# A small feature network's 16 relu units: from selector matmuls on TensorE to per-partition scale and bias on ScalarE and VectorE

## The diff under test

The features s of both sequences go into one tile sf of 128 rows (64 features each). For each of the 16 units ScalarE computes relu(w1 * sf + b1) over 128 rows and 512 tokens with that unit's weight and bias per row, into one of two buffers; VectorE multiplies by w2 and adds to unit_sum. These sixteen steps stand in one block: on ScalarE ahead of normed_hidden(0, 0), on VectorE ahead of hidden_low_parts(0, 0). Two copies then put the halves of unit_sum into the last rows of the down projection. The selector, its load (512 KB), the selector matmuls, their bank turns and the sums on TensorE are gone. The weights w1, b1, w2 are loaded by 20 DMAs that pick single elements, and b2 by two; they are waited for with the other last loads.

```diff
-        w1 = sb("w1", [P, NR])
-        b1 = sb("b1", [P, NR])
-        w2 = sb("w2", [P, NR, MG])
+        w1 = sb("w1", [P, INNER])
+        b1 = sb("b1", [P, INNER])
+        w2 = sb("w2", [P, INNER])
...
-        ssp = [sb(f"ssp{b}", [P, T], F32R) for b in range(BATCH)]
+        sf = sb("sf", [P, T])
+        hk = sb("hk", [P, 2, T])
+        unit_sum = sb("unit_sum", [P, T])
...
+        def by_unit(packed):
+            return bass.AP(tensor=packed.tensor, offset=0, ap=[[1, NR], [INNER * NR, P // INNER], [NR, INNER]])
+
+        def by_unit_group(packed, r):
+            row = NR * MG
+            return bass.AP(tensor=packed.tensor, offset=r * MG + P // INNER * (r % PAIRS),
+                           ap=[[INNER * row + 1, P // INNER], [row, INNER]])
...
-        last_loads = [(sel_raw, sel), (n2[:], norm2), (dsk[:], d_skip), (w1[:], w1c), (b1[:], b1c), (b2[M:P], b2c),
-                      (boutb[:], bout), (cmask[:], causal), (w2[:], w2c),
-                      (wo[:], wo_t.rearrange("(k p) n -> p k n", p=P)), (wd[:], wd_t.rearrange("(k p) n -> p k n", p=P))]
+        unit_loads, per = [], P // INNER
+        for half in range(BATCH):
+            at = M * half
+            unit_loads += [(b2[at:at + M], b2c)]
+            unit_loads += [(tile[at:at + M], by_unit(packed)) for tile, packed in ((w1, w1c), (b1, b1c))]
+            unit_loads += [(w2[at + per * r:at + per * (r + 1)], by_unit_group(w2c, r)) for r in range(NR)]
+        last_loads = [(n2[:], norm2), (dsk[:], d_skip), 
+                      (boutb[:], bout), (cmask[:], causal),
+                      (wo[:], wo_t.rearrange("(k p) n -> p k n", p=P)), (wd[:], wd_t.rearrange("(k p) n -> p k n", p=P)), *unit_loads]
...
-            def hidden_units(b, r):
-                g, p = divmod(r, PAIRS)
-                ps = wait_filled(eng, f"h{r}", b)
-                if p > 0:
-                    eng.wait_ge(ev["hk_used"][b], p)
-                elif b > 0:
-                    wait_filled(eng, "gsum", b - 1)
-                else:
-                    eng.wait_ge(ev["gu_lo"], KC)
-                drains(act(hk[:, g], ps[:], ACT.Relu, bias=b1[:, r:r + 1], scale=w1[:, r:r + 1]), f"h{r}", b)
-
-            def feature_sums(b):
-                ps = wait_filled(eng, "gsum", b)
-                drains(act(ff_last[b][M:P], ps[M:P, :], ACT.Identity, bias=b2[M:P]), "gsum", b)
+            def unit(r):
+
+                if r == 0:
+                    eng.wait_ge(ev["load_last"], all_last)
+                    for b in range(BATCH):
+                        wait_drained(eng, "s", b)
+                elif r > 1:
+                    eng.wait_ge(ev["unit_added"], r - 1)
+                act(hk[:, r % 2], sf[:], ACT.Relu, bias=b1[:, r:r + 1], scale=w1[:, r:r + 1]).then_inc(ev["unit_ready"], 1)
+
+            def unit_outputs(b):
+                eng.wait_ge(ev["unit_added"], INNER)
+                act(ff_last[b][M:P], unit_sum[M * b:M * (b + 1)], ACT.Copy).then_inc(ev["units_done"][b], 1)
...
-            def split_s(b):
+            def features(b):
                 eng.wait_ge(ev["load_late"], all_late)
                 ps = wait_filled(eng, "s", b)
-                act(ssp[b][:], ps[:], ACT.Identity, bias=binb[:]).then_inc(ev["shi_done"][b], 1)
+                rows = slice(M * b, M * (b + 1))
+                drains(act(sf[rows], ps[rows, :], ACT.Identity, bias=binb[rows]), "s", b)
...
             hidden_squares(0, 0)
-            feature_sums(0)
-            hidden_units(1, 4)
-            hidden_units(1, 0)
             source_by_step(1, 0)
             hidden_squares(0, 1)
-            hidden_units(1, 1)
-            hidden_units(1, 5)
-            hidden_units(1, 6)
+            unit(0)
+            unit(1)
...
+            unit(15)
+            unit_outputs(0)
+            unit_outputs(1)
             normed_hidden(0, 0)
             normed_hidden(0, 1)
...
-            def split_s(b):
-
-                ps = wait_filled(eng, "s", b)
-                eng.wait_ge(ev["shi_done"][b], 1)
-                drains(stt(ssp[b][M:P], ps[M:P, :], binb[M:P], ssp[b][M:P].bitcast(F32), ALU.add, ALU.subtract), "s", b)
+            def add_unit(r):
+
+                if r == 0:
+                    eng.wait_ge(ev["load_last"], all_last)
+                else:
+                    eng.wait_ge(ev["unit_added"], r)
+                eng.wait_ge(ev["unit_ready"], r + 1)
+                before = b2[:].broadcast_to([P, T]) if r == 0 else unit_sum[:]
+                stt(unit_sum[:], hk[:, r % 2], w2[:, r:r + 1], before, ALU.mult, ALU.add).then_inc(ev["unit_added"], 1)
...
             hidden_norm(0)
             decayed_state(1, 1)
+            add_unit(0)
+            add_unit(1)
...
+            add_unit(15)
             hidden_low_parts(0, 0)
             hidden_low_parts(0, 1)
...
-            def hidden_units(b, r):
-
-                wait_drained(eng, "s", b)
-                eng.wait_ge(ev["wsel"], 1)
-                ps = wait_free(eng, f"h{r}", b)
-                fills(mm(ps[:], selr[:, r], ssp[b][:], start=True, stop=True), f"h{r}", b)
-
-            def feature_sums(b, p):
-                if p == 0:
-                    wait_free(eng, "gsum", b)
-                wait_drained(eng, f"h{p}", b)
-                wait_drained(eng, f"h{p + PAIRS}", b)
-                for g in range(2):
-                    ins = mm(bank[BANK_OF["gsum", b][0]][M + MG * g:M + MG * (g + 1), :], w2[:, p + PAIRS * g], hk[:, g],
-                             start=(p == 0), stop=(p == PAIRS - 1))
-                if p == PAIRS - 1:
-                    fills(ins, "gsum", b)
-                else:
-                    ins.then_inc(ev["hk_used"][b], 1)
...
-                        wait_drained(eng, "gsum", b)
+                        eng.wait_ge(ev["units_done"][b], 1)
```

More of the change, by code:

```diff
@@ L132, in program @@
         spread = sb("spread", [NBC, 2, P], F32R)
-        selr = sb("selr", [P, NR, P], F32R)
         omega = sb("omega", [P, 1])
@@ L158, in program @@
         xnT = halves
-        hk = halves
         wgu_raw = rows3[:].rearrange("p k n -> p (k n)")[:, 0:KC * WG].rearrange("p (k n) -> p k n", k=KC)
@@ L202, in program @@
         SE = V[:, :, 0:W]
-        sel_raw = S[:].rearrange("p c w t -> p (c w t)").rearrange("p (r q) -> p r q", q=P)
         carry_sum, carry_bias = small("carry_sum", NT - 1), small("carry_bias", NT - 1)
@@ L237, in program @@
         once = """load_head load_rest load_late load_last load_gu sfk_clear spread_ready consts kernel_clear
-            sums_clear load_small prep_act wi_hi wi_lo wsel gu_scaled gu_hi gu_lo vec_chain pool_chain
+            sums_clear load_small prep_act wi_hi wi_lo unit_ready unit_added gu_scaled gu_hi gu_lo vec_chain pool_chain
             act_chain""".split()
@@ L242, in program @@
             sx_done read_done zs_done feat_done sf_ready tf_in yg_done hss_done hr_done hn_done hx_done
-            ss_done gs_last shi_done hk_used stored xt_free angle_step carry_done decays_in z_decayed
+            ss_done gs_last units_done stored xt_free angle_step carry_done decays_in z_decayed
             sums_done od_done bc_high bc_low tap_BC tap_u0 tap_u1 tap_u2 tap_u3""".split()
@@ L319, in load @@
                 for dst, src in pairs:
-                    eng.dma_start(dst, src).then_inc(signal, 16)
+                    eng.dma_start(dst, src, allow_slow_non_contiguous=(dst, src) in unit_loads).then_inc(signal, 16)
             def load_x(b):
@@ L587, in constants @@
                 eng.wait_ge(ev["prep_act"], 3)
-            def selector():
-                eng.wait_ge(ev["load_last"], all_last)
-                act(selr[:], sel_raw, ACT.Copy).then_inc(ev["wsel"], 1)
             def scale_gate_up(k):
@@ L810, in _ @@
             gate_input(0, 3)
-            split_s(0)
+            features(0)
             feature_inputs(1, 0)
@@ L816, in _ @@
             inputs(1, 1)
-            selector()
             trig(0)
             tap(0, "u3")
-            split_s(1)
+            features(1)
             table("log")
@@ L859, in _ @@
             state_exponentials(1)
-            hidden_units(0, 0)
             tokens(0, 3)
-            hidden_units(0, 4)
-            hidden_units(0, 1)
-            hidden_units(0, 5)
             table("silu")
             silu_u(1)
[L867 to L870, removed]
             tokens(1, 0)
@@ L873, in _ @@
             hidden_squares(0, 0)
-            feature_sums(0)
-            hidden_units(1, 4)
-            hidden_units(1, 0)
             source_by_step(1, 0)
             hidden_squares(0, 1)
-            hidden_units(1, 1)
-            hidden_units(1, 5)
-            hidden_units(1, 6)
+            unit(0)
+            unit(1)
+            unit(2)
+            unit(3)
+            unit(4)
+            unit(5)
+            unit(6)
+            unit(7)
+            unit(8)
+            unit(9)
+            unit(10)
+            unit(11)
+            unit(12)
+            unit(13)
+            unit(14)
```

(44 more changed lines are left out.)

## The computation

```python
# x: [16, 512, 256]; xn = layernorm(x)
out = x + attn(xn) + ffn(xn)

def attn(x):              # a state-space mixer and a gated feed-forward, both with residuals
    h = x + mixer(rmsnorm(x) * norm1_w)
    hn = rmsnorm(h) * norm2_w
    return h + (silu(hn @ gate_w.T) * (hn @ up_w.T)) @ down_w.T

def ffn(x):               # the feature network: M = 64 features, INNER = 16 units for each
    s = x @ Win + bin_                              # [b, t, 64]
    h = relu(s[..., None] * W1 + b1)                # [b, t, 64, 16]
    g = einsum('btmh,mh->btm', h, W2) + b2          # [b, t, 64]
    return g @ Wout + bout
```

## Where the time went without the edit

| | us |
|---|---|
| median of 3 runs | 211.44 (210.97 to 224.02) |
| span of the profiled execution, slowest core | 223.5 (cores 218.4 to 223.5) |
| TensorE busy | 201.0 (90%) |
| VectorE busy | 124.0 (55%) |
| ScalarE busy | 102.0 (46%) |
| chain that ended last | TensorE 70%, VectorE 10%, DMA 7%, SyncE's issuing 6% |

### Profiler output for the unedited kernel

One profiled execution on the slowest core, in us unless ns is written; L12 is line 12 of the kernel. 1 busy time (PEld: TensorE's weight loads), 2 busy tenths in 40 slices (PEclk: granted clock), 3 DMA queues, 4 the chain that ended last, 5 costly groups with the idle time before them and its releaser, 6 DMA issues.

```text
span 223.5 us, 2998 instructions; the slowest of 8 cores (218.4 to 223.5 us)
## 1 busy us (share of the span) xinstructions
PE 201.0 (90%) x1050; PEld 149.0 (67%) x1050; DVE 124.0 (55%) x254; ACT 102.0 (46%) x170; POOL 84.4 (38%) x80
## 2 busy tenths in 40 slices
PE   4789795998515999999999999999999999999994
PEld 2368473676315977764768766786666888888883
DVE  3689999999961699999503633342404133113111
ACT  0697989688994084919165234102322112221100
POOL 5995979490024814957202085000202027000000
PEclk9999998888755688868888886888888888888999
DMA  5809810456990002042990002000000001000011
GB/s 124 242 5 227 204 52 1 131 146 108 109 92 5 0 0 72 27 71 49 124 89 0 3 11 85 3 0 0 3 0 0 0 0 47 0 4 0 34 60 47
DMA packets 23967, 12.15 MB, mean 54 GB/s; under 512 B 17360, under 2 KB 22800, under 8 KB 23952
## 3 DMA queue, kind: packets, MB, share of 16 engines
q1 hardware_dynamic: 23952, 11.96, 30.7%
HBM read 7.24 MB, written 1.05 MB: 37 GB/s over the span
## 4 chain that ended last, share of the span: by engine, by line
PE 70%; DVE 10%; DMA 7%; SPq 6%; ACT 2%; issue 2%; POOL 1%; DVEq 0%; ACTq 0%
PE ps_a L1445 5%; DMA TFK<-tf_all 4%; DMA TFK<-wi_t 3%; PE ps_a L1403 3%; PE ps_a L1399 3%; SPq L359 3%; PE ps_a L1375 3%; PE ps_t L1445 3%; PE ps_t L1375 3%; PE ps_k L1375 2%; PE ps_k L1445 2%; SPq L367 2%; PE ps_o L1352 2%; PE ps_a L1352 2%; PE ps_t L1272 2%; PE ps_a L1423 2%
## 5 line engine op out<-in xcount | busy, mean ns | idle before, releaser
L515 POOL TENSOR_TENSOR uz<-yw,uz 128x512 f32<-128x512 f32 x8 | 11.1, 1399 | 35.6 <-DVE yw L973 33.3
L1272 PE MATMUL ps_a<-xrh,w_hi 128*128 128x512 f32 (+1 forms) x28 | 12.2, 436 | 2.1 <-ACT xrh L634 1.4
L1272 PE MATMUL ps_k<-xrh,w_hi 128*128 128x512 f32 x26 | 12.0, 463 | 1.0 <-DVE w_lo L922 1.0
L1375 PE MATMUL ps_t<-TFK,SFK 128*128 128x128 f32 x32 | 6.3, 363 | 7.2 <-DMA TFK<-tf_all 7.2
L444 POOL TENSOR_SCALAR res<-rows,mv,row_scale 128x256 f32<-128x256 f32 x8 | 12.1, 1520 | 0.0
L1273 PE MATMUL ps_a<-xrh,w_lo 128*128 128x512 f32 (+1 forms) x28 | 11.8, 420 | 0.0
L611 ACT ACTIVATE rows<-ps_k,b,w 128x512 f32<-128x512 f32 x9 | 6.8, 772 | 10.6 <-PE ps_o L1352 7.4
L1272 PE MATMUL ps_t<-xrh,w_hi 128*128 128x512 f32 x24 | 11.0, 460 | 0.0
L1375 PEld LDWEIGHTS ps_t<-TFK,SFK 128*128 128x128 f32 x32 | 5.9, 274 | 7.7 <-DMA TFK<-tf_all 7.6
L1273 PE MATMUL ps_k<-xrh,w_lo 128*128 128x512 f32 x26 | 11.0, 422 | 0.0
L1273 PE MATMUL ps_t<-xrh,w_lo 128*128 128x512 f32 x24 | 10.6, 440 | 0.0
(11 more groups left out here) (290 smaller groups left out, 549.5 us busy)
## 6 DMA issues: line engine op xcount, KB each, us to landing
rows<-wgu_t SPq DMA_DIRECT2D x1, 1408.0 KB, 7.2
rows<-x SPq DMA_DIRECT2D x4, 256.0 KB, 3.1
TFK<-wi_t SPq DMA_DIRECT2D x1, 1024.0 KB, 7.3
SFK<-SF SPq DMA_DIRECT2D x16, 64.0 KB, 3.4
TFK<-tf_all SPq DMA_DIRECT2D x4, 256.0 KB, 5.6
rows<-x SPq DMA_DIRECT2D x2, 512.0 KB, 4.3
wd<-wd_t SPq DMA_DIRECT2D x1, 768.0 KB, 8.5
TFK<-tf_all SPq DMA_DIRECT2D x4, 192.0 KB, 8.3
```

Of the source, the lines that this page charges most:

```text
L515: pool_tt(zs[b][:, :, at], yw[:, w % 2], zs[b][:, :, at], ALU.mult).then_inc(ev["yg_done"][b], 1)
L1272: mm(ps[rows_out, :], w_hi[:, k, at], xrh[:, k], start=(k == 0), stop=False)
L1375: ins = mm(ps[:, W * k:W * (k + 1)], SFK[:, 4 * i + k, w], TFK[:, 4 * i + k, w], start=True, stop=True)
```

## A guess before measuring

From about 70 us on, the path was taken to run through TensorE nearly without a gap. 211.4 us + 6 (later gate and up) - 3.2 (sums, selectors) + 1.5 (clock) gave about 216 us, range 210.5 to 221 us.

## Timing with the edit

The changed kernel took 224.84 us (median of 4 runs, 222.78 to 227.06); the kernel before took 211.5 us beside it. By the medians it is 13.3 us slower.

A forecast was written before the change was run, and what follows sets the result against it.

The forecast's parts named there:

- the sign and the place: Whole kernel: slower by over 2% 0.47, within 2% 0.40, faster 0.13; new chain before the gate and up matmuls.
- The block of additions: On VectorE behind the decayed state: sixteen additions in series, about 0.80 us each, take 12.8 us; ScalarE hides in two buffers.
- the 4.3 us forecast: Whole kernel: net loss from 6 us later, 3.2 us given back and 1.5 us for the clock.
- some 14 us taken off TensorE: On TensorE: eight rounds of sums and sixteen selector matmuls go, about 14 us; little of it can be kept.
- The additions start 10.2 us after that: On VectorE: first addition follows the decayed state, 10.2 us after the second sequence's first window kernel starts, near 126.5 us.
- The copies and the high and low parts: After the additions: two copies into the feature rows take 1.3 us, the hidden rows' high and low parts 2 us.
- gate and up matmuls start 6 us later: On TensorE: gate and up matmuls start near 142.5 us instead of 136.69 us, 6 us later.
- Later sums and selectors: On TensorE after the gate and up matmuls start: removed sums and selectors give back 3.2 us.
- The low clock after the gap: On TensorE: idling some 10 us in two gaps lowers the granted clock, adding 1.5 us.
- The single-element loads: Issuing queue: 28 issues instead of 11 end near 29.5 us, before the 41 us gate and up load; no charge.
- The differences are added to the median: Whole kernel: 6 us, less 3.2 us, plus 1.5 us are added to 211.4 us, giving about 216 us.
- The strongest way to the other side: Second sequence's window kernels: transfers land 4 us earlier still and the clock does not fall; then 210.5 us.

## Review

### Why the prediction was wrong

It had the sign and the place right, and forecast 216 us (210.5 to 221 us) from 211.4 us; the kernel took 224.84 us, some 9 us more. Two steps failed. The block of additions was priced at 12.8 us and lasted 17.5 us (3 below), and durations read at a granted clock of 0.81 were added to a median that belongs to a higher one (9 below). On a chip at 0.81 the change cost 7.6 us, 3.3 us more than the 4.3 us forecast; the other 5.7 us of the miss came with the clock, and they are what took the time out of the range.

The main cause of the loss is the block of sixteen dependent pairs of unit and addition that stands between the first sequence's norm and its gate and up matmuls. It lasts 17.5 us, and TensorE is idle for 17.1 us, since ScalarE takes the normed rows only behind its units. On a chip where the kernel before took 226.7 us, the changed kernel took 234.3 us, and with seven of the sixteen additions moved into idle time of VectorE 227.8 us; without the units it took 219.3 us on a chip where the kernel before took 225.7 us. TensorE's time from the second sequence's first window kernel to those matmuls is 17.2 us before, 32.3 us with the block and 16.3 us without it. Unless another is named, the times of the kernels before and changed are from two traces of one chip, at 0.81.

1. *Of some 14 us taken off TensorE little is kept, since the second sequence's window kernels wait for transfers that VectorE's features feed.* Right. Without the units the kernel is only 6.4 us faster than before. The window kernels start 3.2 us earlier (121.20 to 117.98 us; 3 us was forecast; single traces scatter by up to 1.6 us here), and TensorE now waits for the DMA there, 3.0 us.
2. *The additions start 10.2 us after that.* They start 11.3 us after it (117.98 to 129.28 us). The granted clock was 0.60 in 115 to 125 us, after the wait for the transfers; the second and third group of eight window kernel matmuls took 1.92 and 1.91 us, the fourth 1.34 us, where before each took 1.24 us. The length of the stretch from the window kernels to the end of the decayed state goes with the clock: 11.4 us at 0.66 in the changed kernel, 10.6 us at 0.71 with the units spread behind the norm, and 10.2 us at 0.81 before, where TensorE had more to do in it.
3. *Sixteen additions take 12.8 us, at 0.80 us each, and ScalarE's part hides in two buffers.* This is the first of the two steps that failed: 17.5 us. First, two of them ran while GpSimd added the residual and the bias, and took 2.83 and 2.73 us instead of 0.75 us, 4.1 us in all. With GpSimd's two additions put behind its next gate all sixteen took 0.75 us, and the stretch from the window kernels to the gate and up matmuls was 4.2 us shorter. That kernel took 230.4 us, 1.022 of before and not 1.029; the intervals of the two ratios overlap, so what the collision costs in total time is not settled. The Trainium skill, "SBUF — State Buffer", section "SBUF: two separate sides", says that a VectorE operation with two SBUF inputs and a GpSimd operation that reads SBUF exclude each other for the whole instruction. The trace from the result's chip agrees that the addition waits: it was issued at 126.42 us, GpSimd's 2.74 us one began at 125.97 us, and the addition ended 0.5 us after it, though alone it takes 0.75 us. Second, two buffers don't hide ScalarE: a unit (0.82 us), a hand-over, an addition (0.76 us) and another hand-over make 1.70 us for two units, 0.85 us each and not 0.80; over fourteen units that is 0.7 us. The GpSimd operations could have been seen: they stand in the trace before at 129.23 to 134.39 us, just where the block was to begin (129.75 us):

```profile
129.23 2.73 POOL L526 TENSOR_TENSOR res<-res,rows 128x1024 f32<-128x1024 f32 x1 [6.24 <-DVE rows L1126]
132.04 2.35 POOL L532 TENSOR_TENSOR res<-res,boutb 128x1024 f32<-128x1024 f32 x1
```

4. *The copies and the high and low parts take 3.3 us more.* 3.5 us (146.83 to 150.31 us). Right.
5. *So gate and up matmuls start 6 us later.* 11.9 us later (138.45 to 150.31 us): the 6 us forecast, and nearly all the rest from points 2 and 3 (1.1 and 4.7 us).
6. *Later sums and selectors give back 3.2 us.* The stretch to the second output projection is 3.0 us shorter. Right.
7. *The low clock after the gap costs 1.5 us.* The clock is low there, 0.60 over 5.7 us; but before it was 0.65 over 5.6 us in the same place, so hardly anything was added there. It was new in point 2 instead, where it had been 0.81 before.
8. *The single-element loads cost nothing, as they end near 29.5 us.* The last is issued by 38.45 us, one of them having held the queue for 4.63 us; 3.8 us were left before the next load could start anyway. Right in what it costs, wrong in its size.
9. *The differences are added to the median.* This is the second step that failed. The durations were read from an execution at a granted clock of 0.81, and added to a median of 211.4 us that belongs to faster ones. At 0.81 the change costs 7.6 us, against 4.3 us forecast, and steps 2, 3 and 7 account for that, less 1.1 us that the last stretch gave back. On the chip of the result it costs 13.3 us. The kernel before is 15.2 us faster there (226.7 to 211.5 us) and the changed one only 9.4 us (234.3 to 224.8 us). Cores of one chip show the same: with the kernel before, cores at a high clock (0.89 to 0.96) had a median span of 209.0 us and the others 222.2 us; with the changed kernel two cores at 0.88 took 219.0 and 223.7 us, and the others 229.3 us. So the loss grows with the granted clock, from 7 to some 12 us. This points to the units, and not to the matmuls that are gone: without the units the cores were some 6 us ahead of before at either clock (202.2 against 208.0 us, with two cores at the high one, and 215.7 against 222.0 us). The block itself took the same time at either clock (17.52 us on the result's chip, 17.55 us at 0.81). How the 5.7 us divide by stretch stays open, since no trace of the kernel before at that clock was had. The Trainium skill, "TensorE: Matmul & The Clock Gate", part 1, tells of a limiter that holds a whole die at 13/16 of 2.4 GHz. The 0.81 in the dense stretches of two chips agrees with the size; that it holds a whole die does not agree, and here the measurement decides: in one execution cores 0 and 1 had a mean clock of 0.958 and 0.951 while cores 2 and 3 of their die had 0.842 and 0.836, and on the chip of the result all eight cores were granted 1.00 from 155 to 185 us.

The strongest way to the other side, transfers 4 us earlier with no loss of clock, did not come about.

### What to carry to other kernels

A unit of work that leaves the busiest engine saves only where that engine is what the next step waits for, and a serial block between a norm and its projection costs nearly its full length (a block of 17.5 us, and 16.0 us between the stretch with it and the stretch without). Before placing such a block, read what the third engine does in that stretch: here two GpSimd additions of 2.7 us, which met no such block before, made the block 4 us longer. Seven of sixteen additions in an idle stretch of VectorE cost nothing; and two durations may only be added when they were read at the same granted clock.

### What the runs showed of the hardware that was not expected

- A VectorE addition of 128x512 f32 with both inputs in SBUF took 0.75 us alone and 2.83 us beside a GpSimd addition of 128x1024, with nothing else changed.
- A DMA of 1,024 single elements held the issuing queue for 0.61 to 4.63 us (the four such loads: 1.75, 4.63, 0.61 and 1.47 us), where a plain load took 0.43 us.
- After TensorE's idle 17.1 us its granted clock was 0.61 over the next 5.6 us and then 1.00. With the units spread behind the norm, on a chip at 0.81, a wait of 2.1 us ended at 150.92 us, and the granted clock was 0.50 to 0.52 from 151 to 160 us, though TensorE was busy for all of these 9 us.
- The same change measures 1.029 on a chip whose dense stretches run at 0.81 and 1.0585 on one where they run at 1.00. In some executions a few cores of a chip, mostly two, had a mean clock of 0.88 to 0.96, while the others had 0.77 to 0.85.
